# Third mixture of a four-layer block: capacity blocks in place of every expert on every token

## The diff under test

The third MoE no longer runs every expert on every token. For each batch the router's running count gives each chosen token a row in its expert's 128-row block (`slots2`); GpSimd scatters the token's row, 144 floats wide with its slots, weights and number, into memory `s2` with one indirect DMA for each tile of 128 tokens and each of the 4 choices (64 in all, `dispatch2`). When all batches are scattered, the 32 blocks are loaded as 8 groups of 4 experts, pass gate, up and down with 128 rows each in float32, are weighted (`out2`), and are scattered by 32 indirect DMAs to the token's place in `y2` (`back2`), which has four parts, one for each choice; `owners2` works out the places. The four parts are loaded for each batch; GpSimd adds two of them together, VectorE the rest to x (`pair_sum2`, `combine2`). `s2` and `y2` are filled with zeros by two DMAs in an earlier stage.

The filter and router of all four batches now stand ahead of the MoE (`MIX2`: 21 more steps after the loop of the 46 blocks), and the fourth layer's chains of all four batches behind it, 4 steps apart, with the shared products from step 17 on (`CH`, `SH_UP`). Odd and even batches use different PSUM banks there. The layer norms of these chains are applied by ScalarE. The fourth MoE's 47 blocks and their gather are as before.

```diff
-FFT1 = dict(add0=32, mom0=33, add1=34, rows0=35, to0=36, mom1=36, mul0=37, back0=38, rows1=38, upd0=39, mom5=40, to1=40, mul1=41,
-            back1=42, rows5=42, upd1=43, xt5=44, low5=44, logits5=45, score5=46, choose5=47, cum5=48, end5=48, comb5=49)
...
-CH_BASE = [20, 37, 54, 68]
-SH_AT = 68
-CH_LATER = {(2, "cum"): 79, (2, "slots"): 79, (2, "scatter"): 80}
...
+ROW2, CAP2, E2 = 144, 128, 32
+MIX2 = dict(add=(32, 34, 53, 56), mom4=(33, 36, 54, 57), ln4=(34, 37, 55, 58), halves=(35, 38, 55, 58), to=(36, 40, 56, 59),
+            mul=(37, 41, 57, 60), back=(38, 42, 58, 61), upd=(39, 43, 59, 62), mom5=(40, 44, 60, 63), ln5=(41, 45, 61, 64),
+            xt=(42, 46, 62, 65), logits=(43, 47, 63, 66), score=(44, 48, 64, 67), choose=(45, 49, 65, 68), cum=(46, 50, 66, 69),
+            slots=(47, 51, 67, 70))
+SCAT2 = [(48, 48, 49, 49, 50, 50, 51, 51, 52, 52, 52, 52, 53, 53, 53, 53),
+         (54, 54, 54, 55, 55, 55, 56, 56, 56, 57, 57, 57, 58, 58, 58, 58),
+         (67, 67, 67, 67, 68, 68, 68, 68, 69, 69, 69, 69, 70, 70, 70, 70), (71,) * 16]
+END2 = 72
...
+CH = dict(add=-1, mom6=0, scl6=1, xt6=2, scores=3, exp=4, norm=5, pt=6, ptc=7, val=7, up=8, scl7=9, xt7=10, logits=12, top=13,
+          choose=14, cum=16, slots=17, scatter=18)
+CH_STEP = 4
+CH_END = CH_STEP * (B - 1) + CH["scatter"] + 4
...
+SH_UP = {17 + i: i for i in range(12)}
+SH_DOWN = {22: 0, 26: 1, 30: 2}
...
+                    sp.wait_ge(q["zp_set"], 3)
+                    rows = s2.rearrange("(p r) c -> p (r c)", p=128).rearrange("p (r c) -> p r c", c=512)
+                    sp.dma_start(rows, zeros[:, :].unsqueeze(1).broadcast_to([128, 32 * ROW2 // 512, 512])).then_inc(d_zero, 16)
+                    rows = y2.rearrange("(p r) c -> p (r c)", p=128).rearrange("p (r c) -> p r c", c=512)
+                    sp.dma_start(rows, zeros[:, :].unsqueeze(1).broadcast_to([128, 16, 512])).then_inc(d_zero, 16)
...
+            sp.wait_ge(q["f_add"], past["f_add"] + 2)
+            rows_of(2)
+            rows_of(3)
...
+            sp.wait_ge(q["f_upd"], past["f_upd"] + B)
+            for i in range(N_L3):
+                load_layer3(i)
+            sp.wait_ge(q["f_add"], past["f_add"] + B)
+            sp.wait_ge(d_scat2, S2_BASE + 16 * 16 * B)
+            for g in range(NG2):
+                src = s2[512 * g:512 * g + 512, :].rearrange("(e p) c -> p e c", p=128)
+                sp.dma_start(xe2[:, 4 * g:4 * g + 4, :], src).then_inc(d_xe2[g], 16)
+            sp.wait_ge(d_y2, Y2_BASE + 16 * E2)
+                for j in range(4):
+                    src = y2[B * S * j + S * b:B * S * j + S * b + S, :].rearrange("(k p) d -> p k d", p=128)
+                    sp.dma_start(cols4(y2_in[b][:, j, :]), src).then_inc(d_x[b], 16)
...
+            def dispatch2(n, j):
+
+                k, i = divmod(j, 4)
+                if j == 0:
+                    pool.wait_ge(q["f_idx"], past["f_idx"] + n + 1)
+                    pool.wait_ge(q["f_ln5"], past["f_ln5"] + n + 1)
+                    pool.wait_ge(q["f_tok"], 1)
+                    if n == 0:
+                        pool.wait_ge(d_zero, 16 * (NZ + 2))
+                pool.indirect_dma_start(s2, bass.IndirectOffsetOnAxis(idx2[:, n, k, i:i + 1], 0), xs2[:, TB * n + k, :], None,
+                                        bounds_check=last_slot, oob_is_err=False).then_inc(d_scat2, 16)
+
+            def back2(e):
+
+                if e % 4 == 0:
+                    pool.wait_ge(q["f_ye"], past["f_ye"] + e // 4 + 1)
+                    pool.wait_ge(q["f_meta"], past["f_meta"] + e // 8 + 1)
+                pool.indirect_dma_start(y2, bass.IndirectOffsetOnAxis(idb2[:, e:e + 1], 0), xe2[:, e, 0:128], None,
+                                        bounds_check=last_row2, oob_is_err=False).then_inc(d_y2, 16)
+
+            def pair_sum2(n):
+
+                pool.wait_ge(d_x[n], 48 + 64)
+                pool.tensor_tensor(y2_in[n][:, 0, :], y2_in[n][:, 0, :], y2_in[n][:, 1, :], ALU.add).then_inc(q["f_pair"], 1)
+
...
+            def mix2(g):
+
+                if at2(g, "add", 0):
+                    pool.wait_ge(q["w_sb"], 1 + SPECTRA)
+                    pool.memset(xs2[:, :, 137:ROW2], 0.0)
+                    pool.tensor_copy(xs2[:, :, 136], tokid).then_inc(q["f_tok"], 1)
+                for n in range(B):
+                    if at2(g, "mom4", n):
+                        rsqrt2(4, n)
+                    if at2(g, "mom5", n):
+                        rsqrt2(5, n)
+                for n in range(B):
+                    for j in range(16):
...
+            def slots2(n):
+
+                m_, w_ = selm[:, :, 0:E2], wsel[:, :, 0:E2]
+                dve.wait_ge(q["cum_ps"], n + 1)
+                cum = TF[n % 2][:, 0:128].rearrange("p (k e) -> p k e", k=TB)
+                link(dve.scalar_tensor_tensor(m_, cum, CAP2 + 0.5, m_, ALU.is_lt, ALU.mult))
+                link(dve.tensor_tensor(v2, cum, base2.unsqueeze(1).broadcast_to([128, TB, E2]), ALU.add))
+                dve.sem_inc(free2(n), 1)
+                link(dve.tensor_tensor(v2, v2, m_, ALU.mult))
+                for t in range(TB):
+                    last = dve.max(t8[:, t, :], v2[:, t, :])
+                link(last)
+                picks = t8[:, :, 0:4]
+                dve.tensor_copy(xs2[:, TB * n:TB * n + TB, 128:132], picks)
+                dve.tensor_scalar(far2, picks, 0.5, float(SKIP), ALU.is_lt, ALU.mult)
+                link(dve.tensor_tensor(eq2, v2.unsqueeze(2).broadcast_to([128, TB, 4, E2]), picks.unsqueeze(3).broadcast_to([128, TB, 4, E2]),
+                                       ALU.is_equal))
+                dve.scalar_tensor_tensor(idx2[:, n, :, :], picks, -1.0, far2, ALU.add, ALU.add)
+                link(dve.tensor_tensor(eq2, eq2, w_.unsqueeze(2).broadcast_to([128, TB, 4, E2]), ALU.mult))
+                dve.tensor_reduce(xs2[:, TB * n:TB * n + TB, 132:136], eq2, AX, ALU.add).then_inc(q["f_idx"], 1)
+                dve.wait_ge(q["f_idx"], past["f_idx"] + n + 1)
...
+            def owners2(p):
+
+                e = slice(8 * p, 8 * p + 8)
+                r = xe2[:, e, :]
+                for g in (2 * p, 2 * p + 1):
+                    dve.wait_ge(d_xe2[g], X2_BASE[g] + 16)
+                dve.tensor_tensor(mid2, r[:, :, 136].unsqueeze(2).broadcast_to([128, 8, 4]), kid2.unsqueeze(1).broadcast_to([128, 8, 4]), ALU.add)
+                link(dve.tensor_tensor(meq2, r[:, :, 128:132], slot2[:, e].unsqueeze(2).broadcast_to([128, 8, 4]), ALU.is_equal))
+                link(dve.tensor_tensor(mid2, mid2, meq2, ALU.mult))
+                dve.tensor_reduce(idf2[:, e], mid2, AX, ALU.add)
+                link(dve.scalar_tensor_tensor(meq2, meq2, tg[:, 6:7], r[:, :, 132:136], ALU.mult, ALU.mult))
+                dve.tensor_scalar(idb2[:, e], idf2[:, e], float(SKIP), None, ALU.add)
...
+            def out2(g):
+
+                dve.wait_ge(q["f_dn"], past["f_dn"] + g + 1)
+                if g % 2 == 0:
+                    dve.wait_ge(q["f_meta"], past["f_meta"] + g // 2 + 1)
+                for h in range(2):
+                    e = slice(4 * g + h, 4 * g + 4, 2)
+                    last = dve.tensor_tensor(xe2[:, e, 0:128], cols4((U[1], ACC)[h])[:, 0:2, :],
+                                             gate2[:, e].unsqueeze(2).broadcast_to([128, 2, 128]), ALU.mult)
+                last.then_inc(q["f_ye"], 1)
+
+            def combine2(n):
+
+                dve.wait_ge(d_x[n], 48 + 64)
+                dve.wait_ge(q["f_xsh"], past["f_xsh"] + n + 1)
+                xb = x[:, TB * n:TB * n + TB, :].rearrange("p k d -> p (k d)")
+                for j in (2, 3):
+                    link(dve.tensor_tensor(xb, xb, y2_in[n][:, j, :], ALU.add))
+                dve.wait_ge(q["f_pair"], n + 1)
+                dve.tensor_tensor(xb, xb, y2_in[n][:, 0, :], ALU.add).then_inc(q["f_x"], 1)
...
-                    pool.tensor_tensor(hb[:, k % 4, :], hb[:, k % 4, :], wsb[:, w % 3, :], ALU.mult).then_inc(q["w_used"], 1)
...
+            def up2(g):
+
+                pe.wait_ge(q["f_xec"], past["f_xec"] + g + 1)
+                if g >= 2:
+                    pe.wait_ge(q["f_hm"], past["f_hm"] + g - 1)
+                else:
+                    pe.wait_ge(q["f_ssil"], past["f_ssil"] + B)
+                for i in range(4):
+                    c, h = divmod(4 * g + i, 2)
+                    last = mm(G[g % 2][:, 128 * i:128 * i + 128].rearrange("p (a n) -> p a n", a=2), xe2t[:, g % 2, 128 * i:128 * i + 128],
+                              w2x[:, c:c + 17:16, 64 * h:64 * h + 64], True, True)
+                last.then_inc(q["f_up"], 1)
...
+            def down2(g):
+
+                pe.wait_ge(q["f_htc"], past["f_htc"] + g + 1)
+                if g >= 1:
+                    pe.wait_ge(q["f_ye"], past["f_ye"] + g)
+                else:
+                    pe.wait_ge(q["f_smul"], past["f_smul"] + B)
+                for i in (0, 2, 1, 3):
+                    c, h = divmod(4 * g + i, 2)
```

(90 more changed lines are left out.)

773 lines of the change are left out of this document (415 added, 358 removed).

## What the kernel has to compute

```python
def _L2_xattn_ref(q, k, weight, kp_w, kp_b):        # FFT filter along the tokens of a batch
    k_mod = k.mean(axis=1) @ kp_w.T + kp_b
    dynamic_weight = weight[None, :, :] * k_mod[:, :, None]
    q_f = jnp.fft.rfft(q, axis=1)
    w_f = jnp.fft.rfft(dynamic_weight, n=n, axis=2)
    return jnp.fft.irfft(q_f * jnp.transpose(w_f, (0, 2, 1)), n=n, axis=1).astype(q.dtype)

def _L2_ffn_ref(x, gate_w, bias, W1, W3, W2, sw1, sw3, sw2):
    D, I, E, K = 128, 64, 32, 4
    T = 2 * 256
    C = 2 * T * K // E                               # 128 rows of capacity for each expert
    X = x.reshape(-1, D)                             # all 2048 tokens
    scores = jax.nn.sigmoid((X @ gate_w.T).astype(jnp.float32))
    _, idx = jax.lax.top_k(scores + bias[None, :], K)
    w = jnp.take_along_axis(scores, idx, axis=-1)
    w = w / jnp.clip(jnp.sum(w, axis=-1, keepdims=True), 1e-12, None)
    eid = idx.reshape(-1)
    onehot = (eid[:, None] == jnp.arange(E)[None, :]).astype(jnp.int32)
    pos = jnp.take_along_axis(jnp.cumsum(onehot, axis=0) - 1, eid[:, None], axis=1)[:, 0]
    valid = pos < C                                  # later tokens of a full expert are dropped
    posc = jnp.minimum(pos, C - 1)
    Xrep = jnp.repeat(X, K, axis=0)
    xe = jnp.zeros((E, C, D), x.dtype).at[eid, posc].add(jnp.where(valid[:, None], Xrep, 0))
    h = jax.nn.silu(jnp.einsum('ecd,edi->eci', xe, W1)) * jnp.einsum('ecd,edi->eci', xe, W3)
    ye = jnp.einsum('eci,eid->ecd', h, W2)
    yrows = ye[eid, posc] * jnp.where(valid, w.reshape(-1), 0)[:, None]
    out = yrows.reshape(-1, K, D).sum(axis=1)
    return (out + jax.nn.silu(X @ sw1.T) * (X @ sw3.T) @ sw2.T).reshape(x.shape)

x = x + tanh(g_xattn[2]) * _L2_xattn_ref(_layernorm(x), ctx, ...)
x = x + tanh(g_ffn[2]) * _L2_ffn_ref(_layernorm(x), ...)
x = x + tanh(g_xattn[3]) * _L3_xattn_ref(ctx, ctx, _layernorm(x), ...)   # attention over 32 keys
x = x + tanh(g_ffn[3]) * _L3_ffn_ref(_layernorm(x), ...)                 # 16 experts, top 2, one shared
```

## Baseline

| | |
|---|---|
| time, median of 3 (lowest to highest) | 858.79 us (857.3 to 861.2) |
| span of the profiled execution | 847.9 us |
| PE (TensorE matmul) busy | 734.1 us, 87% |
| DVE (VectorE) busy | 540.4 us, 64% |
| ACT (ScalarE) busy | 341.4 us, 40% |
| POOL (GpSimd) busy | 390.3 us, 46% |
| chain that ended last, by engine | PE 46%; DVE 28%; issue 8%; POOL 7%; DMA 5%; ACT 3%; SPq 2% |

### One profiled run, no edit

How to read it: one execution, slowest core, us unless ns; L and a number is a source line. 1 busy time by engine, 2 the same in 40 slices (tenths; PEclk the granted TensorE clock), 3 DMA queues, 4 the chain that set the end, 5 groups by cost and what they waited for, 6 DMA issues and landing times.

```text
span 847.9 us, 13657 instructions
## 1 busy us (share of the span) xinstructions
PE 734.1 (87%) x3849; PEld 536.0 (63%) x3855; DVE 540.4 (64%) x1781; ACT 341.4 (40%) x770; POOL 390.3 (46%) x381
## 2 busy tenths in 40 slices
PE   7889899998989678878987888798998977879995
PEld 3567677777767356657887886465755544646663
DVE  3477879696987378844432767867676643434564
ACT  0334354545455345426444344224343434213441
POOL 2000045455456344463763434645467772244772
PEclk8999999999999999968998999999999997898998
DMA  5022659594939711026688533333237630013325
GB/s 149 14 53 61 214 185 286 165 305 155 312 125 316 212 26 32 17 94 166 180 225 236 160 104 112 112 87 102 87 103 205 184 101 10 17 35 86 101 67 149
DMA packets 100010, 113.43 MB, mean 134 GB/s; under 512 B 22137, under 2 KB 71936, under 8 KB 99810
## 3 DMA queue, kind: packets, MB, share of 16 engines
q1 hardware_dynamic: 93536, 103.33, 42.4%
q0 software_dynamic: 5024, 8.54, 3.0%
q10 hardware_dynamic: 1378, 0.69, 0.3%
HBM read 74.03 MB, written 40.38 MB: 135 GB/s over the span
## 4 chain that ended last, share of the span: by engine, by line
PE 46%; DVE 28%; issue 8%; POOL 7%; DMA 5%; ACT 3%; SPq 2%; ACTq 0%; POOLq 0%; DVEq 0%
PE psum L1238 40%; DVE psum L2385 3%; POOL hb L746 2%; DVE hb L2387 2%; POOL s L814 2%; PE psum L1681 1%; DVE xn L1940 1%; DMA l_lo<-wd 1%; DVE hb L2378 1%; DVE mr L2038 1%; DVE const L1994 1%; DVE stats L1927 1%; POOL s L792 1%; DVE wk L1995 1%; POOL l_lo L780 1%
## 5 line engine op out<-in xcount | busy, mean ns | idle before, releaser
L1238 PE MATMUL psum<-xt_hi,wa_hi 128*128 128x512 f32 x272 | 127.0, 467 | 3.7 <-DVE hb L2387 3.0
L751 POOL TENSOR_TENSOR h_lo<-hb,h_hi 128x512 fp32r<-128x512 f32 x68 | 87.9, 1293 | 78.2 <-ACT h_hi L973 77.9
L819 POOL DMA_INDIRECT y<-xn x93 | 92.2, 991 | 64.6 <-DVE xn L2130 33.9
L1238 PE MATMUL psum<-xt_lo,wa_hi 128*128 128x512 f32 x272 | 109.0, 401 | 0.0
L966 ACT ACTIVATE hb<-psum 128x512 f32<-128x512 f32 x136 | 79.9, 591 | 57.8 <-PE psum L1238 56.7
L746 POOL TENSOR_TENSOR hb<-hb,wsb 128x512 f32<-128x512 f32 x64 | 82.3, 1286 | 39.9 <-DVE hb L2378 28.5
L1238 PE MATMUL psum<-hb,wa_hi 128*128 128x512 f32 x136 | 74.4, 629 | 12.3 <-POOLq L748 11.8
L723 POOL TENSOR_TENSOR rstd<-veps,neghalf 128x4 f32<-128x4 f32 x20 | 20.3, 1016 | 133.3 <-DVE veps L1932 132.9
L973 ACT ACTIVATE h_hi<-hb 128x512 fp32r<-128x512 f32 x68 | 42.9, 631 | 75.4 <-DVE hb L2387 51.4
L1238 PEld LDWEIGHTS psum<-xt_hi,wa_hi 128*128 128x128 f32 x272 | 52.7, 194 | 24.4 <-DVE hb L2387 5.9
L1238 PEld LDWEIGHTS psum<-xt_lo,wa_hi 128*128 128x128 f32 x272 | 52.6, 193 | 16.7 <-issue 7.7
(11 more groups left out here) (348 smaller groups left out, 1611.0 us busy)
## 6 DMA issues: line engine op xcount, KB each, us to landing
s<-l_lo SPq DMA_DIRECT2D x20, 1386.0 KB, 8.7
l_lo<-wd SPq DMA_DIRECT2D x128, 128.0 KB, 4.4
wsb<-wd SPq DMA_DIRECT2D x128, 128.0 KB, 3.0
l_hi<-in_pack SPq DMA_DIRECT2D x24, 322.0 KB, 3.3
l_lo<-in_pack SPq DMA_DIRECT2D x22, 322.0 KB, 3.5
xn<-s SPq DMA_DIRECT2D x93, 66.0 KB, 1.9
stage<-in_pack SPq DMA_DIRECT2D x13, 256.0 KB, 2.7
l_lo<-in_L_ffn_routed_w SPq DMA_DIRECT2D x12, 256.0 KB, 4.1
```

Source lines behind the costliest of these rows:

```text
L751: pool.tensor_tensor(h_lo[:, k % 3, :], hb[:, k % 4, :], h_hi[:, k % 3, :].bitcast(F32), ALU.subtract).then_inc(q["hlo_pool"], 1)
L819: pool.indirect_dma_start(y3, bass.IndirectOffsetOnAxis(xe3[:, j % XE, 128:129].bitcast(I32), 0), xe3[:, j % XE, 0:128], None, bounds_chec ...
L1238: return pe.matmul(o, l, r, start=start, stop=stop, skip_group_check=True)
```

## A guess before measuring

GpSimd's scatters were taken to bound the stage ahead, then chain latency and loaded TensorE and VectorE the tail: 858.8 - 39 gained + 24 given back + 1 for zeroing = 845 us, range 815 to 876.

## Measured

Change in run time: +5.2%.

The changed kernel took 903.37 us (median of 4 runs, 900.37 to 906.46), the kernel before 858.04 us beside it: a ratio of 1.0518, 95% interval 1.0459 to 1.0578. It is slower by 5.2%, or 45 us. The profiled spans are 898.7 and 847.9 us, 50.8 us apart.

The account below looks back on a forecast made before the run.

Parts of the forecast that it names:

- TensorE's work goes away: Third mixture: the change takes away nearly all matmul time of the dense mixture, which holds the core about 523 to 698 us.
- GpSimd sets the stage: Ahead of the third mixture: GpSimd, not TensorE, ends the stage, with 64 scatters taking 81 us and norms between them.
- the last blocks don't change: Fourth mixture, behind the tail: the last blocks are unchanged by the edit.
- price for one indirect DMA: GpSimd's queue: consecutive scatters start 1.27 us apart, so the 64 ahead take 81 us.
- the 32 scatters back: Behind the third mixture's blocks: returning the results takes 41 us and paces the groups.
- the end of the scatters ahead: Stage ahead of the third mixture's blocks: filters, routers and 64 scatters end near 600 us.
- the forecast 63: Scatters' end to batch 0's x: loading and first group 12 us, scatters back 41, loading back and adding 10.
- gain of 39 us: Up to the tail: batch 0's x ready near 663 us, where the old last chain began near 702 us.
- the strongest way to the other side: Scatters start late, stage ends 10 us later; chains take 3 us a step, about 102 us; near 869 us; slower 0.29.
- I expect 88 us: Tail before the fourth mixture's first block: four bare chains in 34 steps, against 64 us before; 24 us given back.
- a step of the first half: Tail before the shared products start at step 17: latency alone, at 2 to 2.6 us a step.
- The two new zero fills: Earlier stage: zeroing two more buffers may cost 1 us or so.

## Afterwards

### Why the prediction was wrong

The prediction was 845 us, 815 to 876, with 57% on faster; the kernel took 903.4 us.

**Right: TensorE's work goes away, GpSimd sets the stage, and the last blocks don't change.** The dense mixture had held the core from 523.4 us to 706.8 us, 183 us. In its place 32 blocks take 23 us. The prediction's price for one indirect DMA held: GpSimd's indirect DMAs follow each other every 1.28 us (0.97 us busy, 0.30 us issue), as forecast from the old ones at 1.27 us, and the 32 scatters back take 41 us, of which 32 us stand alone behind the blocks. From the first block of the fourth mixture to the end it is 82.4 us, against 82.3 us. For indirect transfers the Trainium skill, in "DMA: Bandwidth & Descriptors", section "Issuing engine by pattern", gives GPSIMD as the issuing engine. In this trace all 96 of the new ones are on GpSimd.

**Wrong by 29 us: the end of the scatters ahead, "near 600 us".** The prediction added up the 64 scatters, with the norms' work between them, to this time. They ended at 629.4 us. The profiled execution was already 8 us late before this stage, at 299.3 us, where the kernel before stood at 291.0. For the rest, the count of the scatters was priced (81 us), but as if they ran without a pause. From the first (524.8 us) to the end of the last it was 104.7 us. GpSimd ran its operations in the order of its program, and the norms of batches 2 and 3 need it too. The first such norm was ready at 540 us and ran at 547.8 us behind 16 scatters of batch 0; the chains of those batches came so late that GpSimd then idled 14 us and had 32 scatters still to run from 588 us on. With the scatters of batches 0 and 1 only spread over more steps, it was 9 us less from the first scatter to the last, and the kernel's ratio was 1.0379 (1.0287 to 1.0472) in place of 1.0518 (1.0459 to 1.0578). With 48 of the 64 scatters left out the last one started 39.7 us sooner and the ratio was 1.0004 (0.9961 to 1.0046), though that kernel computes only a part of the mixture. From the end of the scatters to batch 0's x it took 66 us, near the forecast 63. So that x was ready at 695.4 us and not at 663 us. The prediction counted its gain of 39 us from 702 us, where it let the old tail begin; the x of the last batch was ready only at 706.8 us. This slip adds as much to the gain as to the old tail and drops out of its sum. From 706.8 us the gain in the traces is 11 us. The prediction had named late scatters as a part of the strongest way to the other side, but priced them at 10 us.

**Wrong by 33 us, and the main cause of the loss: the tail, "I expect 88 us".** The tail is the stretch from the third mixture's x to the fourth mixture's first block. The change puts all four chains of the fourth layer there, bare, with the shared products only from step 17 on. It took 121 us (695.4 to 816.3 us), where the kernel before took 59 us from the last batch's x to the same matmul. The prediction took a step of the first half at 2 to 2.6 us; the first 12 steps, from 692.3 to 738.1 us (batch 0's add to batch 3's), took 3.8 us each, and all 34 took 3.6 us each. Its other way had 3 us a step, 102 us, and that was too little as well. A step is not the mean of its operations but a row of hops between engines: add, moments, power, scaling, transpose, copy, scores, softmax. Each engine takes the pieces of the four batches in one fixed order, and so it waits at one batch's piece with the next batch's behind it. VectorE stood still for 7.7 us at batch 0's scores.

That this comes from the arrangement of the tail, and not from the sparse mixture, is shown by the kernel before with its dense mixture kept, its three hidden chains moved behind it and the shared products begun at step 17, as in the change. Its tail went from 57.4 to 115.2 us, and it took 884.5 us, a ratio of 1.0266 (1.0169 to 1.0364). Leaving the dense mixture, the three chains shortened it by 32 us; the tail grew by 58 us. With the chains of the changed kernel 2 steps apart in place of 4, and its shared products from step 11, the same work took 15 us less in the tail, again at the low clock; the kernel took 880.5 us, a ratio of 1.0282. So the order of the pieces is a part of the loss.

**The rival inside the tail: the late shared products.** From the first shared product to the first block's transpose it took 58.4 us in the kernel before, 56.1 us in the changed one and 58.3 us in the one with the dense mixture kept. All that the tail lost stands ahead of the first shared product, in steps where TensorE was busy 26.9 us of 65 (692 to 757 us). Of the 63.5 us ahead of it, the first 34.7 passed until batch 0's chain gave the x that its shared products need (x3t, ready at 730.2 us). The other 28.8 us they were held back only by their place in TensorE's order, step 17. Both runs that moved the chains moved the shared products with them, and none kept the chains 4 steps apart with these products as early as they could run. So how the 62 us divide between the chains as such and the shared products held back stays open.

**The other rival that the runs did not settle: TensorE's clock.** It was granted 0.50 (1.2 GHz) from 660 to 760 us, in which no matmul ran until 700 us and TensorE was busy 29.9 us in all, and this the prediction left out. "TensorE: Matmul & The Clock Gate" in the Trainium skill says, in "Part 1: The HAM clock gate", that the default state is throttled and activity releases the throttle; the trace agrees, with 0.88 from 757 to 816 us, where TensorE was busy 47.2 us of 59. Two kernels with unread matmuls raised the mean clock of the tail's first half from 0.50 to 0.79 and 0.70, with a tail 2 us shorter and 2.5 us longer. But from batch 1 on the pieces on the path still ran at the old durations (1.11 us for a batch's four transposes against 0.60 us at full clock), so these runs do not price the clock. An estimate from such durations is 8 us of the 62, and at most 13 us of the first half, half of the 26.9 us in which TensorE was busy there; neither is shown. The tail of the kernel with the dense mixture kept had the same low clock, 0.51 in its first half.

**Where the 51 us of the profiled spans went:** 8 us were there ahead of all that was rearranged (299.3 us against 291.0), and nothing shows that the change makes them, since the kernel with the dense mixture kept and no new scatters or zero fills stood at 301.7 us at that point; some 20 us were gained from there to the x with which the tail starts; 62 us were lost in the tail, the main cause; 0 behind it. Between the medians it is 45 us. The two new zero fills, put at 1 us, can't be seen apart: sixteen reductions of VectorE beside them took 60.0 us against 59.4.

### What to carry to other kernels

A dense stage that looks like waste may be paying for the latency of everything woven into it. Before you take it away, list what it hides, and price each of those as if it stood alone, hop by hop along its dependences, not by the busy time of its operations. Where several short chains share in-order queues, the order of their pieces counts: put the next batch's ready work ahead of this batch's wait, and keep long runs of indirect DMAs from standing in front of small operations that others wait for. Work that is free to run, like the shared products here, is worth trying among the bare chains and not behind them; no run here tried that in full.

### What the runs showed of the hardware

- The spacing of indirect DMAs on GpSimd was the same for two sizes: 1.28 us from start to start for 128 rows of 144 floats, and for 128 rows of 128 floats. The last token row's scatter landed 2.1 us after its start (628.46 us), the last scatter back 2.2 us after its start (683.48 us).
- TensorE's granted clock does not stay up on a burst of fillers: they ended at 707.0 us at 1.00, and batch 1's transposes at 712.06 us already took 1.11 us in place of 0.60 us, with the granted clock at 0.50. So the mean clock of a long stretch can rise (0.50 to 0.70 here) while the tail gets no shorter (125.2 us against 122.7).
- With 16 scatters in place of 64, and so not the full mixture, the sparse kernel came out even with the dense one (ratio 1.0004) although all its products still ran. So 48 small indirect DMAs in one queue were worth some 40 us.
